# One tile ahead instead of two in steps 16 to 20: moving the sampling of a deformable convolution inside a fused loop

## The chip, the cores and the metric

The kernel runs on one core of one Trainium2 chip. The time is the device time of one execution in microseconds (us); of several runs the median is given. The engines are named as in the profile: PE is TensorE (matrix products and transposes), ACT is ScalarE, DVE is VectorE, POOL is GpSimd, SP the engine that issues most DMAs. PEld is PE's loading of weights, which overlaps its matmuls.

## What is computed

Eight images of 128 channels and 56 x 56 pixels, all in fp32, go through two layers. The reference, cut to what matters:

```python
# layer 0: deformable 3x3 convolution on the group-normalised image
offset = conv2d(gn(x), offset_w) + offset_b          # 18 numbers per pixel
p = pixel + tap + offset                             # 9 sampling points per pixel
x_off = g_lt*gather(lt) + g_rb*gather(rb) + g_lb*gather(lb) + g_rt*gather(rt)
x = x + conv2d(x_off, conv_w, stride=3)
# layer 1: causal attention and a sparse feed-forward over the 3136 tokens
t = to_tokens(x)
q, k, v = ln(t) @ Wq.T, ln(t) @ Wk.T, ln(t) @ Wv.T
t = t + softmax(causal(q @ k.T * 128**-0.5)) @ v
probs = softmax(ln(t) @ gate_w.T + gate_b, axis=tokens)   # 64 experts, each takes its 8 best tokens
t = t + scatter_add(experts(pooled tokens) weighted by probs)
```

## The kernel before

**Tiles and steps.** An image is 25 tiles of 128 pixels (`TILES`; the last has 64), and the first part of the kernel is one loop over steps, one for each tile of all eight images and 16 more. `image_of(step)` gives the image b and the step s inside it, 0 to 24. Every engine has its own instruction stream, written out in advance in a fixed order, and each stream runs strictly in that order; semaphores join them.

**What one step does.** A step works on several tiles at once, at different stages:

- The samples of a tile further on. POOL gathers them (L592, nine indirect DMAs for nine taps, into a ring of five tiles, `RING`; tile t waits at L590 for PE to have transposed tile t-5). ACT multiplies the first value of each tap by its weight (L620, nine instructions in three pieces of three, `scale_first`), DVE multiplies the second and adds (L889, nine, `add_second`).
- The convolution of tile `step`. PE transposes the nine sample blocks (L1201, three pieces, each waiting for DVE's piece), ACT copies them (`keep_samples`, L625), PE multiplies with the weights (L1209), DVE adds the result to the tokens (L1005).
- The attention scores of tile step-6 (PE L1227, DVE L901), the exponential of tile step-7 (ACT L721), its transposes (PE L1236), ACT's copies of these (`keep_prob`, L639) and the product with the values (PE L1250), and the closing of tile step-8 (DVE L934). A tile attends to the tiles before it, so this work grows with the tile's number. The scores and the products are cut into chunks of 512 keys.
- Extra work, given by a table `MISC` of (s, place, what, image, number): keys, values and queries, the gate's logits, the next image's offsets. At s = 17 the query of four tiles is made in the middle of the attention part (PE L1136, ACT L662). At s of 13, 13, 14, 16 and 17 DVE computes the next image's sampling positions (`INDEX`).

**Order inside a step.** On PE: L1201 for this step's tile, up to three chunks of scores, extra work, L1209, the transposes and products of the attention with further extra work between. On ACT: the exponential, the copies of the samples, extra work, the first copies of the transposed probabilities, and then the scaling of the tiles ahead (L620): one piece behind each further copy where the attended tile has three chunks or more, the rest behind the last. On DVE: closing the old tile, the scores, L1005, and then L889 for the tiles ahead.

**How far ahead.** `ahead(step)` says how many tiles beyond its own have been sampled when the step ends (1: just the tile that the next step needs): `sampled_by(step)`, their number, is step + 1 + `ahead(step)`, and `sample_pieces(step)` lists the pieces of the tiles from `sampled_by(step - 1)` up to that. With a constant `ahead` one tile is sampled in each step; where it falls by one a step samples nothing, and where it rises by one a step samples two. Before the change it is 1 in image 0 up to s = 20, and otherwise 3 for s of 5 to 9, and 2.

A second part of the kernel, behind the loop, runs the experts and writes the output.

Of the kernel before, what the change touches and what calls it, by code (L numbers as in the profile page):

```python
# [99 lines left out]
               ("turn", 1), ("rows", 5), ("rows", 6), ("setup", 0), ("chunk", 2), ("chunk", 3), ("turn", 2), ("turn", 3),  # L100
               ("chunk", 4), ("chunk", 5), ("turn", 4), ("turn", 5), ("chunk", 6), ("turn", 6))
LOAD_STEP = 15
AHEAD_THREE, BACK_TO_TWO, AHEAD_TWO = 5, 10, 21


def misc_at(step, place):
# [76 lines left out]
def ahead(step):  # L183

    b, s = divmod(step, TILES)
    if b == 0 and s < AHEAD_TWO:
        return 1
    if AHEAD_THREE <= s < BACK_TO_TWO:
        return 3
    return 2  # L190


def sampled_by(step):

    return min(ALL, step + 1 + ahead(step)) if step >= 0 else 1
# [1433 lines left out]
```

How the kernel before makes its waits and increments, by code:

```python
    def __call__(self, sem, n):  # L271
        if n > self.seen.get(sem, 0):
            self.eng.wait_ge(sem, n)
            self.seen[sem] = n
# [1093 lines left out]
        @block.gpsimd  # L1368
        def _(pool):
            pool.memset(pooled_t[:, 0:E // 2, :], 0.0).then_inc(padded, 1)
            for r in range(2):
                pool.memset(act_h[r][:], 0.0).then_inc(padded, 1)
            for k in range(TURN_PIECES):
                if k >= STAGES:
                    pool.wait_ge(res_tp, units_of(k - STAGES)[-1] + 1)
                b, h = divmod(k, 2)
                n0, n1 = (0, HALF * PER) if h == 0 else (HALF * PER, TILES)
                pool.dma_start(stage[k % STAGES][:, 0:(n1 - n0) * C].rearrange("p (t c) -> p t c", c=C),
                               t2_dram[b][:, n0:n1, :]).then_inc(stage_in[k % STAGES], 16)
            pm_rows = pm_dram.rearrange("(p h) e n -> p (h e) n", h=2)
            for k in range(TURN_PIECES, TURN_PIECES + 2):
                n0, n1 = HALVES[k - TURN_PIECES]
                pool.wait_ge(res_tp, units_of(k - STAGES)[-1] + 1)
                pool.dma_start(stage[k % STAGES][:, 0:n1 - n0], pm_rows[0][:, n0:n1])\
                    .then_inc(stage_in[k % STAGES], 16)
# [1 line left out]
        @block.sync  # L1388
# [5 lines left out]
            for k in range(ROUNDS):  # L1394
                if WSLOTS <= k + 2 < ROUNDS:
                    sp.wait_ge(first_mm, k + 2 - WSLOTS + 1)
                    load_experts(sp, k + 2, 1, w1, w2, shared, w_in)
```

## Time and profile before

| | |
|---|---|
| time, median of 3 runs | 2724.02 us (2723.86 to 2730.18) |
| the profiled execution | 2730.18 us, span 2728.2 us |
| PE busy | 2547.9 us, 93% |
| DVE busy | 1888.0 us, 69% |
| ACT busy | 1778.7 us, 65% |
| POOL busy | 1773.3 us, 65% |
| mean granted clock of PE | 0.973 |

The span is the time from the first to the last instruction of the profiled execution. A busy PE is one that has a matmul or transpose under way. The granted clock (PEclk) is a share of full speed, which is 2.4 GHz; its other level, 0.50, is 1.2 GHz.

### The profile page before, as it was taken

What the parts mean: (1) busy time and instruction counts of PE and PEld (TensorE: products, weight loads), DVE (VectorE), ACT (ScalarE), POOL (GpSimd) and SP (SyncE); (2) the same over time, 40 slices, a digit from 0 to 9 for tenths busy, and PEclk for the clock granted to TensorE, in tenths of its full rate; (3) what the DMA queues carried; (4) which work ended last, traced back from release to release, by engine and by line L of the source; (5) the groups of instructions that cost most, each with busy time, mean ns of one, the idle gap of its engine ahead of it and who ended that gap; (6) DMA issues with size and microseconds to landing.
All of it is one profiled execution on the core that took longest, in us unless ns stands there. A gap on an engine that the chain in (4) does not pass through costs nothing. (4 is left out here: it accounts for less than half of the span.)

```text
span 2728.2 us, 53901 instructions
## 1 busy us (share of the span) xinstructions
PE 2547.9 (93%) x19262; PEld 2044.1 (75%) x19262; DVE 1888.0 (69%) x7300; ACT 1778.7 (65%) x4144; POOL 1773.3 (65%) x1831
## 2 busy tenths in 40 slices
PE   4688999999999999999999999999999998999687
PEld 3466787788878887788877887788778887787564
DVE  4456776886678767876688776877688766775425
ACT  3455667776677767677776767776777667765320
POOL 4777776777667775777677776777677776750000
PEclk8799999999999999999999999999999999999789
DMA  6354333653356334643356334634355333432299
GB/s 189 112 159 134 118 112 117 159 139 113 103 158 152 117 114 119 158 132 113 94 172 149 114 108 130 164 118 121 100 168 148 113 111 110 119 85 97 83 392 394
DMA packets 218149, 382.63 MB, mean 140 GB/s; under 512 B 43785, under 2 KB 128713, under 8 KB 216987
## 3 DMA queue, kind: packets, MB, share of 16 engines
q0 software_dynamic: 88992, 250.76, 31.6%
q1 hardware_dynamic: 126299, 113.98, 14.1%
q10 hardware_dynamic: 2592, 14.45, 1.3%
q8 instruction: 154, 2.52, 0.4%
q14 instruction: 112, 0.92, 0.1%
HBM read 316.92 MB, written 62.13 MB: 139 GB/s over the span
## 5 line engine op out<-in xcount | busy, mean ns | idle before, releaser
L592 POOL DMA_INDIRECT shared<-pair_table,idx x1800 | 1752.8, 974 | 670.8 <-issue 537.5
L1250 PEld LDWEIGHTS bank_o<-vals,prob_t 128*128 128x128 f32 x4800 | 583.9, 192 | 123.2 <-ACT prob_t L639 67.6
L1250 PE MATMUL bank_o<-vals,prob_t 128*128 128x128 f32 x4800 | 612.6, 277 | 38.3 <-ACT prob_t L639 38.3
L889 DVE SCALAR_TENSOR_TENSOR shared<-shared,wb 128x128 f32<-128x128 f32 x1800 | 514.5, 347 | 170.5 <-ACT shared L620 169.6
L639 ACT ACTIVATE prob_t<-bank_r 128x512 f32<-128x512 f32 (+2 forms) x704 | 369.8, 546 | 396.5 <-PE bank_r L1236 394.9
L620 ACT ACTIVATE shared<-shared,wa 128x128 f32<-128x128 f32 x1800 | 561.2, 391 | 65.8 <-DMA shared<-pair_table,idx 64.7
L901 DVE CUSTOM_DVE_ANT_0 prob<-bank_r,mask 128x512 f32<-128x512 f32 (+2 forms) x704 | 427.8, 624 | 239.1 <-PE bank_r L1227 220.3
L1227 PE MATMUL bank_r<-keys,qt 128*128 128x512 f32 (+3 forms) x1344 | 587.8, 554 | 0.8 <-ACT qt L662 0.3
L1209 PE MATMUL bank_r<-convw_t,smp_t 128*128 128x128 f32 x3600 | 479.5, 279 | 3.2 <-ACT smp_t L625 2.3
L1209 PEld LDWEIGHTS bank_r<-convw_t,smp_t 128*128 128x128 f32 x3600 | 443.3, 195 | 45.6 <-ACT smp_t L625 28.9
L1236 PE MATMUL bank_r<-ident,prob 128*128 128x128 f32 x2504 | 366.9, 273 | 4.1 <-ACT prob L721 4.0
L1227 PEld LDWEIGHTS bank_r<-keys,qt 128*128 128x128 f32 x1344 | 229.1, 194 | 143.3 <-issue 140.9
L721 ACT ACTIVATE prob<-prob,nmax 128x1664 f32<-128x1664 f32 (+23 forms) x200 | 325.2, 1626 | 14.8 <-DVE nmax L1019 13.5
L1236 PEld LDWEIGHTS bank_r<-ident,prob 128*128 128x128 f32 x2504 | 291.8, 141 | 19.2 <-issue 12.7
L1201 PE MATMUL bank_r<-ident,shared 128*128 128x128 f32 x1800 | 252.6, 285 | 54.2 <-DVE shared L889 54.2
L1201 PEld LDWEIGHTS bank_r<-ident,shared 128*128 128x128 f32 x1800 | 211.1, 146 | 77.7 <-DVE shared L889 67.7
L625 ACT ACTIVATE smp_t<-bank_r 128x384 f32<-128x384 f32 x600 | 249.4, 485 | 11.5 <-PE bank_r L1201 10.3
L1005 DVE TENSOR_TENSOR t<-bank_r,t 128x128 f32<-128x128 f32 x200 | 57.0, 285 | 133.9 <-PE bank_r L1209 133.9
L934 DVE SCALAR_TENSOR_TENSOR t<-bank_o,inv_total,t 128x128 f32<-128x128 f32 x192 | 67.3, 351 | 50.8 <-PE bank_o L1250 39.1
L1111 PE MATMUL bank_r<-shared,offw_t 128*32 128x448 f32 x896 | 97.9, 554 | 0.0
L1370 POOL MEMSET pooled_t<- 128x1024 f32 x1 | 1.0, 951 | 143.4 <-POOLq L330 143.4
L1132 PEld LDWEIGHTS bank_r<-wv_t,keys 128*128 128x128 f32 x400 | 54.6, 197 | 29.7 <-issue 29.7
(189 smaller groups left out, 2262.0 us busy)
## 6 DMA issues: line engine op xcount, KB each, us to landing
shared<-in_dram SPq DMA_DIRECT2D x32, 1024.0 KB, 18.0
shared<-pair_table,idx POOLq DMA_INDIRECT x1800
pair_table<-rows_out SPq DMA_DIRECT2D x112, 256.0 KB
t<-in_dram SPq DMA_DIRECT2D x48, 256.0 KB
t_dram<-t SPq DMA_DIRECT2D x48, 256.0 KB
shared<-in_dram SPq DMA_DIRECT2D x7, 1568.0 KB, 13.9
stage<-t_dram POOLq DMA_DIRECT2D x8, 832.0 KB, 7.4
pm_dram<-logit SPq DMA_DIRECT2D x8, 800.0 KB, 6.3
```

The source lines that it names most:

```text
L592: pool.indirect_dma_start(g[t % RING][:, n, :], None, pair_table[b % 2], bass.IndirectOffsetOnAxis(ap=idx[:, b % 2, i * TAPS + n:i * TAPS ...
L620: last = act.activation(first, first, ACT.Copy, scale=wa[:, b % 2, i * TAPS + n:i * TAPS + n + 1])
L625: act.activation(smp_t[p][:], ring_bank(("smp", t, p))[:, 0:3 * P], ACT.Copy).then_inc(smp_ev, 1)
L639: act.activation(prob_t[q % 3][:, 0:w], ring_bank(("prob", t, c))[:, 0:w], ACT.Copy)\
L721: act.activation(row, row, ACT.Exp, bias=nmax[r][:, 0:1], accum_out=total[r][:, 0:1])\
L889: last = dve.scalar_tensor_tensor(first, g[t % RING][:, n, C:], wb[:, b % 2, i * TAPS + n:i * TAPS + n + 1], first, ALU.mult, ALU.add)
L901: dve.tensor_tensor_reduce(prob_at(t, k0, w), ring_bank(("score", t, c))[:, 0:w], m, 1.0, NEG, ALU.add, ALU.max, cmax[t % 2][:, c:c + 1]). ...
L1201: last = pe.transpose(bank[:, n * P:(n + 1) * P], g[step % RING][:, 3 * p + n, 0:C], ident[:])
L1209: last = pe.matmul(ring_bank(("conv", step, 0))[:, 0:P], smp_t[p][:, n % 3 * P:(n % 3 + 1) * P], convw_t[:, n, :], start=(n == 0), stop=(n ...
L1227: last = pe.matmul(bank[:, 0:w], qt[k % 2][:, at:at + P], key_chunk(tb, k0, w), start=True, stop=True)
L1236: last = pe.transpose(ring_bank(use)[:, n * P:(n + 1) * P], prob_at(v, k0 + n * P, P), ident[:])
L1250: last = pe.matmul(attn_ps, prob_t[q % 3][:, n * P:(n + 1) * P], vals[:, slot(tb, at), :], start=(at == 0), stop=(at == ti))
```

## The change

In images 1 to 7, `ahead` is 1 instead of 2 for s of 16 to 20. So, counted inside the image, step 16 samples no tile where it did tile 18; steps 17 to 20 sample tiles 18 to 21 where they did 19 to 22; and step 21 samples tiles 22 and 23 where it did 23. In image 0 `ahead` was 1 there already.

```diff
-AHEAD_THREE, BACK_TO_TWO, AHEAD_TWO = 5, 10, 21
+AHEAD_THREE, BACK_TO_TWO, BACK_TO_ONE, AHEAD_TWO = 5, 10, 16, 21
...
     if AHEAD_THREE <= s < BACK_TO_TWO:
         return 3
-    return 2
+    return 1 if BACK_TO_ONE <= s < AHEAD_TWO else 2
```

Both are read by ACT's stream (`scale_first`) and DVE's (`add_second`) through `sample_pieces`. The streams of PE, POOL and SP are the same instructions in the same order.

## Rows read from the trace of the kernel before

**Rows 1.** The page's part 1: busy us (share of the span) x instructions.

```profile
PE 2547.9 (93%) x19262; PEld 2044.1 (75%) x19262; DVE 1888.0 (69%) x7300; ACT 1778.7 (65%) x4144; POOL 1773.3 (65%) x1831
```

**Rows 2.** The waits of PE, whole span: us in total, times, longest.

```profile
PE bank_r L1201 <- DVE shared L889: 54.2, 30, 13.3
PE bank_o L1250 <- ACT prob_t L639: 38.3, 27, 4.2
```

**Rows 3.** Windows: length, busy us (x instructions) per engine, PEclk; image 3, steps 15 to 21.

```profile
1159.73:1234.54 74.81, 74.69 (x524) 61.16 (x523) 57.83 (x226) 55.93 (x132) 56.84 (x60) 1.00 0.46 128
```

**Rows 4.** Windows of steps 17, 18-20, 21, 17-24: image 0, image 3; then image 1.

```profile
263.57:277.57 14.00, 12.44 (x70) 8.75 (x69) 7.45 (x26) 7.48 (x18) 10.65 (x12) 0.88 0.35 104
277.57:312.19 34.62, 34.13 (x244) 28.16 (x243) 26.40 (x106) 25.05 (x58) 26.39 (x28) 1.00 0.39 115
312.19:327.06 14.87, 13.06 (x84) 9.79 (x83) 9.43 (x34) 11.02 (x28) 11.21 (x13) 1.00 0.36 102
263.57:367.14 103.57, 99.71 (x678) 80.06 (x677) 73.63 (x290) 71.82 (x165) 78.59 (x83) 0.98 0.38 113
...
1178.36:1188.54 10.18, 10.05 (x67) 7.79 (x66) 7.09 (x28) 7.48 (x18) 7.79 (x8) 1.00 0.35 104
1188.54:1222.06 33.52, 33.52 (x244) 28.23 (x243) 26.24 (x109) 25.06 (x58) 25.49 (x27) 1.00 0.37 112
1222.06:1234.54 12.48, 12.48 (x84) 9.82 (x83) 6.80 (x25) 8.51 (x19) 9.43 (x11) 1.00 0.37 106
1178.36:1274.62 96.26, 96.14 (x675) 79.21 (x674) 70.71 (x283) 69.32 (x156) 73.05 (x77) 1.00 0.38 113
572.81:669.08 96.27, 96.15 (x675) 79.22 (x674) 70.55 (x284) 69.31 (x156) 73.07 (x77) 1.00 0.38 113
```

**Rows 5.** Timeline of image 3, step 17 into 18: start us, us; ACT, DVE, PE.

```profile
1180.58 0.60 ACT L662 ACTIVATE qt<-bank_r 128x512 f32<-128x512 f32 x1 [1.10 <-PE bank_r L1136]
1181.08 2.73 ACT L620 ACTIVATE shared<-shared,wa 128x128 f32<-128x128 f32 x9
...
1182.08 2.63 DVE L889 SCALAR_TENSOR_TENSOR shared<-shared,wb 128x128 f32<-128x128 f32 x9 [2.85 <-ACT shared L620]
...
1181.94 1.15 PE L1201 MATMUL bank_r<-ident,shared 128*128 128x128 f32 x9
1182.92 2.74 PE L1227 MATMUL bank_r<-keys,qt 128*128 128x512 f32 x6
```

**Rows 6.** Timeline of PE, image 0, step 17 into 18.

```profile
268.52 0.55 PE L1201 MATMUL bank_r<-ident,shared 128*128 128x128 f32 x3 [0.91 <-DVE shared L889]
...
270.65 4.44 PE L1227 MATMUL bank_r<-keys,qt 128*128 128x512 f32 x6
```

**Rows 7.** Timeline of step 21 into 22: image 0's ACT and PE, image 3's ACT.

```profile
317.42 4.49 ACT L620 ACTIVATE shared<-shared,wa 128x128 f32<-128x128 f32 x15
...
324.31 0.94 PE L1209 MATMUL bank_r<-convw_t,smp_t 128*128 128x128 f32 x6 [0.95 <-ACT smp_t L625]
...
1227.29 1.85 ACT L620 ACTIVATE shared<-shared,wa 128x128 f32<-128x128 f32 x6
```

**Rows 8.** Window behind image 0's wait at step 18.

```profile
270.80:274.20 3.40, 3.40 (x6) 1.34 (x5) 2.06 (x8) 1.19 (x4) 2.52 (x3) 0.50 0.30 90
```

**Rows 9.** Windows of step 12: image 2, image 3.

```profile
823.29:832.62 9.33, 8.80 (x69) 7.42 (x70) 6.97 (x27) 6.17 (x14) 7.23 (x7) 1.00 0.59 150
1125.31:1136.24 10.93, 10.46 (x69) 8.65 (x70) 7.07 (x27) 6.11 (x14) 8.50 (x9) 0.84 0.61 150
```

**Rows 10.** Image 7, step 19 on ACT and PE; windows of steps 19-20, images 7 and 3.

```profile
2404.84 0.98 ACT L620 ACTIVATE shared<-shared,wa 128x128 f32<-128x128 f32 x3 [2.21 <-DMA shared<-pair_table,idx]
...
2406.04 0.49 PE L1250 MATMUL bank_o<-vals,prob_t 128*128 128x128 f32 x2 [0.87 <-ACT prob_t L639]
...
2402.42:2425.98 23.56, 22.69 (x163) 18.70 (x162) 16.62 (x67) 17.04 (x40) 17.82 (x19) 1.00 0.50 117
1199.63:1222.06 22.43, 22.43 (x163) 18.63 (x162) 16.89 (x68) 17.09 (x40) 16.95 (x19) 1.00 0.35 103
```

## The prediction

> **What bounds the kernel now.** I read the page's table of engines first [rows 1]: the reader is to see that PE is busy 93% of the span. So the kernel is bound by TensorE, and an edit to the order of work on ScalarE (ACT) and VectorE (DVE) can only matter through what PE waits for. The list of PE's waits comes next [rows 2]: 54.2 us for the samples that DVE finishes (L889) and 38.3 us for ACT's copies of the transposed probabilities (L639). The first of the two is what the edit touches, since it decides how early a tile's samples are made.
>
> A total doesn't say where the waits lie, so I cut the span into steps. One step of the loop has one L1005 on DVE, the addition that takes the convolution's result; from L1005 to L1005 is the length of a step (image 3, step 17, begins at 1178.36). Between L1005 of step 15 and that of step 22 of image 3, 74.81 us, PE is busy for 74.69 us: it waits for 0.12 us [rows 3]. That is the whole stretch that the edit reorders. Nothing is to be won there.
>
> Now image 0. Its `ahead` is 1 for all steps before 21, and the edit makes steps 16 to 20 of images 1 to 7 the same. From step 17 on, the two programs then handle the same tiles at the same steps: one tile ahead at 17 to 20, and two tiles (22 and 23) at step 21. So the trace of before already holds a run of what the changed images will do, and the work of PE there is the same (678 and 675 records) [rows 4]. Image 0 takes 103.57 us from step 17 to the end of the image. Image 1 takes 96.27 and image 3 96.26, and images 2, 4, 5 and 6 lie within 0.06 of these. The difference, 7.30 us, is what the whole prediction rests on.
>
> **The change part by part.** It adds and removes no instruction. In each of images 1 to 7, tile s+2 is no longer sampled at step s but at s+1, for s of 16 to 20, so step 21 does tiles 22 and 23, where it did 23 alone. One tile costs ACT nine L620, 2.73 us, and DVE nine L889, 2.63 us [rows 5]. No DMA is issued later: GpSimd's gathers wait for L1201 of five tiles before, not for L620 or L889. Image 0 and the second part of the kernel are untouched.
>
> *Step 16: what is freed.* ACT has 2.7 us less and DVE 2.6 us less to do. PE waited for neither (0.12 us in the seven steps [rows 3]), so this is worth nothing. Nor does it give step 17 a lead. At step 17 ACT copies the query before it scales, and that copy waits 1.10 us for PE's query product; the scaling starts right behind it, at 1181.08 [rows 5]. So ACT is already level with PE there, and the freed time at step 16 can't bring tile 18's samples forward.
>
> *Step 17 into 18: the first new wait.* In image 3, DVE's nine additions of step 17 run from 1182.08 for 2.63 us, and PE reaches the transposes of its next tile at 1181.94 [rows 5]. Before, that tile was ready since step 16. After, it is the one being added: its last piece is there at about 1184.7, and three transposes of it remain (0.4 us), so PE leaves for the scores (L1227) at about 1185.2 in place of 1182.92, 2.2 us later. Image 0 shows the same: its step 17 takes 14.00 us against 10.18, 3.82 more, of which 1.60 are a fall of the clock (below) and 2.22 this wait. PE idles 14.00 - 12.44 = 1.56 us in that window [rows 4], the first 0.91 us of it for DVE L889 [rows 6]; the rest of the 2.22 is the transposes done piece by piece.
>
> *Steps 18 to 20.* By the windows of image 0 against image 3: 34.62 - 33.52 = 1.10 us in the three steps [rows 4]. What hides most of the sampling there is the attention work behind the convolution, which grows with the step.
>
> *Step 21 into 22: the second new wait.* Two tiles are due in one step. Image 0 takes 14.87 us against 12.48, 2.39 us more. PE idles 14.87 - 13.06 = 1.81 us of it [rows 4], 0.95 us for ACT's copy of the samples (L625) [rows 7], the rest for DVE. ACT there does fifteen L620 in a row (4.49 us), so its exp and its copies are late; in image 3 it does six (1.85 us) [rows 7]. Queued behind the scaling on ACT are exactly these two, and PE's convolution waits for the second.
>
> *The clock.* In image 0, right behind the wait of step 18, the granted clock is 0.50 for 3.40 us, the 1.2 GHz level, while six matmuls (L1227) take 4.44 us instead of 2.74 [rows 5, 6, 8]. Behind the wait of step 22 no such drop shows (the window of step 21 to 22 has 1.00 [rows 4]). The price of one fall is in images 2 and 3: the same step 12 takes 9.33 us at full clock and 10.93 at a mean of 0.84, 1.60 us more [rows 9]. PE idles about 0.5 us of that step in both (8.80 of 9.33, 10.46 of 10.93), and over images 1 to 6 the clock fell there in two, 3 and 4. So 7.30 us of image 0 are 5.7 us of lateness (2.22 + 1.10 + 2.39 = 5.71) and one fall of 1.6. How many falls come is open: none at least, 14 at most (two waits in each of seven images). By image 0 it is one of two, by the shorter waits of step 12 one of three. I take 6 of 14, 9.6 us. The Trainium skill ("TensorE: Matmul & The Clock Gate", section "HAM oscillation") lays the fall to long idle gaps, far above the ones here; by it these waits would cost no clock, and the sum would be 2763. The trace doesn't agree: it shows the clock at 0.50 behind 1.56 us of idle time in pieces, the longest of 0.91 [rows 4, 6, 8].
>
> *Image 7: a small gain.* GpSimd is late there. At step 19 ACT waits 2.21 us for tile 21's gather, and PE 0.87 us for ACT's copy queued behind it. Steps 19 and 20 take 23.56 us there, against 22.43 in image 3 [rows 10]. After the change tile 21 is sampled at step 20, some 10 us after it has landed, and no other wait stands behind it, so 1.1 us come back.
>
> The sum: 7 x 5.7 = 39.9, less 1.1, plus 9.6 for the clock, 48.4 us. The profiled execution took 2730.18 us (span 2728.2), so its like would take 2778.6. The median of the three runs is 2724.02, and on it the sum gives 2772.4. I predict 2772.
>
> Nothing gives the time back. From step 22 on PE is busy throughout in images 1 to 6, and image 0 is no faster at steps 22 to 24 than the others for having been late. The next image begins with the same `ahead`, and image 1 behind image 0 has the same steps as the others.
>
> **The rivals.**
>
> *No loss of clock.* The waits come, but none lets the clock fall: 2724.0 + 38.8 = 2762.8. For it: image 0's wait at step 22, with 1.81 us of idle time and a clock of 1.00 [rows 4]. Against: step 18 of image 0. Chance 0.13. The Trainium skill's rule on the clock, named above, would come out here too.
>
> *A fall behind nearly every new wait.* 38.8 + 14 x 1.6 = 61.2, 2785. For it: each of the new waits holds three times the idle time of step 12, at which the clock fell in two of six. Chance 0.09.
>
> *Only one of the two waits.* If the freed time at step 16 did carry over to step 17, so that tile 18 were ready, steps 18 and 19 would be free as well: 7 x 2.39 - 1.1 = 15.6, 2740, and with three falls 2744. If it is the wait at 22 that fails to come, 7 x 3.3 - 1.1 = 22, 2746, with three falls 2751. Against both: ACT waits for PE at step 17, and ACT's and DVE's instruction order at these steps is image 0's own. Chance 0.09.
>
> *Not slower.* PE would have to be held up today at steps 15 to 21 by the sampling itself, so that the freed 2.7 us at step 16 reaches it. The row allows 0.12 us per image, 0.8 in seven; with image 7's 1.1 us and both falls at step 12 gone by luck (3.2) that is 5.1 us, 2719, within 0.3%. It decides from 1.2 us per image on, ten times what PE idles there; and tile 18's samples would have to be ready in time besides. Chance 0.06.
>
> That the edit has no effect is excluded: for images 1 to 7 the tile made at each of these steps changes.
>
> **How the numbers follow.** The forecast, some falls and both waits, has 0.63, and 2772 is its time; its own range, 2 to 11 falls, is 2766 to 2780. A difference under 0.3%, 8.2 us here, can't be told from none. The range of 2755 to 2787 takes in no falls and falls throughout, with two microseconds beyond, and below reaches toward the case of one wait; the cases left outside hold some 0.16. Slower 0.94: all but the last rival. Same 0.04, faster 0.02.
>
> **What would show it.** Images 1 to 6 of the changed kernel: step 16 as before (8.7 us); step 17 at 12.4 (14.0 with a fall), 18 to 20 together at 34.6, 21 at 14.9. PE's waits for L889 grow from 54.2 us [rows 2] by 7 x 3 to about 75, and its waits for L625 by 7 x 0.95 = 6.7. PE's busy time grows only by slower matmuls. ACT's wait of 2.21 us in image 7 is gone. I am wrong if step 17 stays near 10.2 us: then something brings the samples forward that I don't see. I am wrong on the clock if the total misses 38.8 + 1.6 per fall counted in the trace.

## The result: slower, and the profile after

The changed kernel takes 2767.26 us (median of 4 runs, 2759.89 to 2781.64) against 2725.12 us: a ratio of 1.0152, 95% interval 1.0117 to 1.0187. The prediction was 2772, within 2755 to 2787. The runs of the changed kernel differ by 22 us, those of before by 6. Four more executions of the changed kernel, the profiled one among them, took 2761.01, 2761.67, 2763.84 and 2770.85 us. The median of all eight is 2762.8, so the 2767.26 leans on how the four fell out, while the lowest, 2759.89, is a firmer mark.

The profiled execution took 2761.01 us, span 2759.0, which is 30.8 us more than before. PE's part of the page and its first waits:

```profile
PE 2556.5 (93%) x19262; PEld 2042.3 (74%) x19262; DVE 1890.7 (69%) x7300; ACT 1777.5 (64%) x4144; POOL 1768.3 (64%) x1831
```

```profile
PE bank_r L1201 <- DVE shared L889: 73.0, 79, 13.3
PE bank_o L1250 <- ACT prob_t L639: 35.9, 26, 4.2
...
PE bank_r L1209 <- ACT smp_t L625: 8.7, 9, 1.2
```

The last of these was, in the kernel before:

```profile
PE bank_r L1209 <- ACT smp_t L625: 2.3, 2, 1.4
```

Against [rows 2] PE waits 18.8 us more for DVE's samples, in 79 places where there were 30, and 6.4 us more for ACT's copy of the samples (L1209). Both are near what was forecast, 21 and 6.7. Now the windows of image 3: steps 16, 17, 18 to 20, 21, and 17 to 24; then 17 to 24 of image 1.

```profile
1175.58:1184.09 8.51, 8.51 (x62) 7.08 (x61) 6.08 (x21) 4.49 (x8) 6.68 (x7) 1.00 0.47 142
1184.09:1196.40 12.31, 10.74 (x70) 8.16 (x69) 7.18 (x26) 7.47 (x18) 9.26 (x11) 1.00 0.36 100
1196.40:1231.01 34.61, 34.12 (x244) 28.16 (x243) 26.52 (x106) 25.03 (x58) 26.37 (x28) 1.00 0.40 114
1231.01:1245.88 14.87, 13.06 (x84) 9.80 (x83) 9.44 (x34) 11.01 (x28) 11.22 (x12) 1.00 0.38 104
1184.09:1285.96 101.87, 98.01 (x678) 79.48 (x677) 73.40 (x290) 71.76 (x165) 77.19 (x82) 1.00 0.39 113
...
569.60:671.47 101.87, 98.01 (x678) 79.47 (x677) 73.09 (x291) 71.78 (x165) 77.34 (x81) 1.00 0.39 113
```

In [rows 4] the same stretches took 10.18, 33.52, 12.48 and 96.26 us. The changed images look like image 0 of before: 12.31 (14.00 there, with a fall of the clock, that is a short stretch at a granted clock of 0.50), 34.61, 14.87, and PE idle for 1.57 us of step 17 and 1.81 us of step 21. PE as it goes from step 17 to the samples of tile 18, where the first new wait is:

```profile
1186.41 1.72 PE L1250 MATMUL bank_o<-vals,prob_t 128*128 128x128 f32 x14
1189.04 0.55 PE L1201 MATMUL bank_r<-ident,shared 128*128 128x128 f32 x3 [0.91 <-DVE shared L889]
1189.92 0.55 PE L1201 MATMUL bank_r<-ident,shared 128*128 128x128 f32 x3 [0.33 <-DVE shared L889]
1190.79 0.55 PE L1201 MATMUL bank_r<-ident,shared 128*128 128x128 f32 x3 [0.33 <-DVE shared L889]
```

The three pieces arrive one by one. In [rows 5] this was one run of nine transposes without a gap. At the end of step 21, in ACT and PE:

```profile
1236.24 4.48 ACT L620 ACTIVATE shared<-shared,wa 128x128 f32<-128x128 f32 x15
1240.62 2.00 ACT L721 ACTIVATE prob<-prob,nmax 128x2048 f32<-128x2048 f32 x1
...
1238.20 0.55 PE L1201 MATMUL bank_r<-ident,shared 128*128 128x128 f32 x3 [0.55 <-DVE shared L889]
1239.06 0.55 PE L1201 MATMUL bank_r<-ident,shared 128*128 128x128 f32 x3 [0.31 <-DVE shared L889]
1239.44 2.74 PE L1227 MATMUL bank_r<-keys,qt 128*128 128x512 f32 x6
1243.13 1.05 PE L1209 MATMUL bank_r<-convw_t,smp_t 128*128 128x128 f32 x7 [0.95 <-ACT smp_t L625]
```

ACT scales fifteen in a row and then computes the exponential, and PE's convolution waits 0.95 us for the copies behind them, as in [rows 7].

Image 7, step 17 and steps 19 to 20:

```profile
2406.95:2420.95 14.00, 12.43 (x70) 8.75 (x69) 6.43 (x23) 7.47 (x18) 10.65 (x12) 0.88 0.37 105
2433.04:2455.60 22.56, 22.56 (x162) 18.52 (x162) 16.84 (x68) 17.00 (x40) 17.08 (x19) 1.00 0.48 116
```

Step 17 is the only step of the changed stretch with a fall in this execution (mean clock 0.88, 14.00 us). Steps 19 and 20 take 22.56 us, 1.00 less than in [rows 10]: the wait for the gather is gone.

So the sum closes. From the first L1005 of an image to that of the next it is 307.2 to 307.3 us in images 1 to 6; before, it was 301.9 to 302.0 in images 1, 2, 5 and 6, which had no fall of the clock: 5.3 us an image. Seven images give 37.3, less 1.0 in image 7: 36.3, and 2724 + 36.3 = 2760, the time of the fastest runs (2759.89 and, below, 2760.48). What a run has above it goes, below, with a lower mean clock. The two profiled executions differ by less, 30.8 us, and that closes too: images 1 to 6 give 28.5 (before, images 3 and 4 had a fall of 1.7 each), image 7 gives 6.4 (with falls at steps 12 and 17 that it did not have), and image 0 and the second part of the kernel, which the edit leaves alone, are 2.9 and 1.1 shorter.

### The profile page after: what moved, and what is told of

Its sections match the earlier page's. It is cut to its first block and busy times, and to the rows that moved or that the text cites. A ratio compares the mean times of both kernels' runs of the same rounds, so it can differ in the third digit from the quotient of the medians.

```text
span 2759.0 us, 53901 instructions
## 1 busy us (share of the span) xinstructions
PE 2556.5 (93%) x19262; PEld 2042.3 (74%) x19262; DVE 1890.7 (69%) x7300; ACT 1777.5 (64%) x4144; POOL 1768.3 (64%) x1831
## 5 line engine op out<-in xcount | busy, mean ns | idle before, releaser
L1209 PE MATMUL bank_r<-convw_t,smp_t 128*128 128x128 f32 x3600 | 478.5, 279 | 8.7 <-ACT smp_t L625 8.7
L1209 PEld LDWEIGHTS bank_r<-convw_t,smp_t 128*128 128x128 f32 x3600 | 443.6, 195 | 49.6 <-ACT smp_t L625 28.0
L1201 PE MATMUL bank_r<-ident,shared 128*128 128x128 f32 x1800 | 262.0, 286 | 73.1 <-DVE shared L889 73.0
L625 ACT ACTIVATE smp_t<-bank_r 128x384 f32<-128x384 f32 x600 | 248.8, 484 | 11.8 <-PE bank_r L1201 10.9
L1005 DVE TENSOR_TENSOR t<-bank_r,t 128x128 f32<-128x128 f32 x200 | 57.1, 286 | 154.1 <-PE bank_r L1209 154.1
L934 DVE SCALAR_TENSOR_TENSOR t<-bank_o,inv_total,t 128x128 f32<-128x128 f32 x192 | 67.3, 350 | 51.4 <-PE bank_o L1250 39.8
```

The lines of the kernel that those rows point to most:

```text
L625: act.activation(smp_t[p][:], ring_bank(("smp", t, p))[:, 0:3 * P], ACT.Copy).then_inc(smp_ev, 1)
L1201: last = pe.transpose(bank[:, n * P:(n + 1) * P], g[step % RING][:, 3 * p + n, 0:C], ident[:])
L1209: last = pe.matmul(ring_bank(("conv", step, 0))[:, 0:P], smp_t[p][:, n % 3 * P:(n % 3 + 1) * P], convw_t[:, n, :], start=(n == 0), stop=(n ...
```

## The experiments

All ratios are to the kernel before, run on the same chip; the times beside them are medians.

**The changed kernel once more.** No edit.

> The changed kernel once more, as the measure for the three beside it. My theory: two waits in each of images 1 to 7 (5.3 us an image by the trace of the changed kernel) and, behind some of them, falls of the clock of 1.6 us each, so a median of 2760 to 2775 and single runs that differ by up to 20 us, with the mean clock lower in the longer runs. A rival, that the spread comes from elsewhere (DMA, start of the run), expects long runs at an unchanged mean clock.

Measured: 2769.87 us (2760.48 to 2778.18, 5 runs), ratio 1.0164 (1.0137 to 1.0191). The mean clock of the five is 0.977, 0.974, 0.973, 0.971 and 0.970 in the order of their times. The profiled one, 2769.87 us, has falls at step 17 of images 3 to 6 and at step 12 of images 4 to 6, none behind step 21. Image 3, step 17, and image 4, step 12:

```profile
1184.96:1198.97 14.01, 12.44 (x70) 8.76 (x69) 7.41 (x27) 7.48 (x18) 10.65 (x12) 0.88 0.37 106
1442.92:1453.75 10.83, 10.43 (x69) 8.64 (x70) 7.06 (x27) 6.04 (x14) 8.39 (x9) 0.84 0.60 151
```

14.01 us against 12.31, so 1.70 for a fall at step 17; 10.83 against 9.33, 1.50, at step 12. Images 1 to 6 together take 1855.4 us here, with seven falls, and 1843.5 in the execution shown above, with none: 11.8 us, 1.7 each, with the same waits in both. (The 1.50 is the part of a fall that lies inside the window of step 12.) Outside these images the two differ too: image 0, which is the same program in both, is 1.0 us longer here, and image 7, which has no fall at steps 12 and 17 here, 3.2 us shorter. The spread goes with the clock: from the shortest run to the longest, 17.7 us apart, the mean clock falls by 0.007, and 0.007 of 2768 us is, as an estimate, 19 us. The rival, long runs at an unchanged clock, is refuted.

**One tile ahead from step 18 only.**

```diff
-AHEAD_THREE, BACK_TO_TWO, BACK_TO_ONE, AHEAD_TWO = 5, 10, 16, 21
+AHEAD_THREE, BACK_TO_TWO, BACK_TO_ONE, AHEAD_TWO = 5, 10, 18, 21
```

> One tile ahead only at steps 18 to 20 of images 1 to 7: step 18 samples nothing, step 21 still does two tiles. My theory (the cost is the wait at each end): no wait at 18, 0.2 us at 20, 2.39 us at 22, so 7 x 2.6 = 18, less 1.1 in image 7, and some 3 falls: 2746, of which step 17 is back at 10.2 us and step 21 stays at 14.9. Rival one, the cost goes with the number of steps that are one tile ahead (three of five): step 21 would be shorter too, 3/5 of the loss. Rival two, all of it is the tight supply at 17 to 19: 2730.

Measured: 2742.58 us (2741.01 to 2745.16), ratio 1.0064 (1.0051 to 1.0078). Image 3, steps 17, 18 to 20, 21:

```profile
1183.04:1193.27 10.23, 10.11 (x68) 7.85 (x67) 7.07 (x28) 7.48 (x18) 7.84 (x8) 1.00 0.36 104
1193.27:1226.96 33.69, 33.69 (x244) 28.20 (x243) 23.98 (x99) 22.67 (x49) 25.59 (x27) 1.00 0.39 111
1226.96:1241.84 14.88, 13.07 (x84) 9.80 (x83) 9.44 (x35) 11.02 (x28) 11.22 (x13) 1.00 0.38 107
```

Step 17 is back, 18 to 20 cost 0.2 us, and step 21 costs all of its 2.4 us. The length of the stretch one tile ahead is not what is paid for. The loss hangs on which steps have the new order.

**The double step at 18 instead of 21.**

```diff
-    return 1 if BACK_TO_ONE <= s < AHEAD_TWO else 2
+    return 1 if BACK_TO_ONE <= s < 18 else 2
```

> One tile ahead only at steps 16 and 17: step 18 samples two tiles in place of step 21. My theory: the first wait stays (1.9 us), and the second moves to step 18 into 19, where it is 0.9 us for DVE and about 1 us for ACT's copy of the samples behind 5.4 us of scaling; step 21 is back at 12.5 us. 7 x 3.8 = 27, less 1.1, and some 4 falls: 2757. Rival, a double step costs nothing if it is early: 7 x 1.9 = 13, 2739 with falls.

Measured: 2754.84 us (2750.94 to 2755.08, 4 runs), ratio 1.0109 (1.0094 to 1.0125). Image 3, steps 17, 18 to 20, 21:

```profile
1182.00:1194.31 12.31, 10.74 (x70) 8.17 (x69) 7.18 (x27) 7.48 (x18) 9.26 (x11) 1.00 0.36 105
...
1194.31:1229.65 35.34, 34.22 (x244) 28.11 (x243) 28.73 (x116) 27.67 (x67) 26.80 (x29) 1.00 0.40 114
1229.65:1242.14 12.49, 12.49 (x84) 9.83 (x83) 6.80 (x26) 8.51 (x19) 9.44 (x11) 1.00 0.38 106
```

Step 17 pays as before, 18 to 20 pay 1.8 us, and step 21 nothing. The second loss follows the double step, and the rival that an early one is free falls. I had expected 2757.

**ACT scales ahead of the query's copy at step 17.**

```diff
                     if c == 1:
+                        while b and s == 17 and pieces:
+                            scale_first(*pieces.pop(0))
                         for use in misc_at(step, "M"):
                             keep_misc(use)
```

> The changed kernel, but at step 17 of images 1 to 7 ACT scales tile 18 ahead of copying the query, for which it waits on PE. My theory: ACT's place in the order sets the first wait; scaling starts 1.7 us earlier, at the end of the last copy of the probabilities, so PE's wait at step 18 shrinks from 1.6 us of idle time to a few tenths: 7 x 1.5 = 10 us less than the changed kernel beside it, and fewer falls. Rival: DVE's own additions, or the query's copy that is now late for the scores of step 18, hold PE for as long, and the time stays.

Measured: 2750.4 us (2747.84 to 2753.36), ratio 1.0091 (1.0078 to 1.0105): 19.5 us less than the changed kernel beside it. Step 17 is 10.60 us in all seven images, 1.71 less, 12 us in seven. ACT and PE at its end in image 3:

```profile
1182.01 2.73 ACT L620 ACTIVATE shared<-shared,wa 128x128 f32<-128x128 f32 x9
1184.63 0.58 ACT L662 ACTIVATE qt<-bank_r 128x512 f32<-128x512 f32 x1
...
1183.02 1.72 PE L1252 MATMUL bank_o<-vals,prob_t 128*128 128x128 f32 x14
1184.59 0.82 PE L1203 MATMUL bank_r<-ident,shared 128*128 128x128 f32 x6
1185.70 0.55 PE L1203 MATMUL bank_r<-ident,shared 128*128 128x128 f32 x3 [0.30 <-DVE shared L891]
```

The scaling now starts 1.0 us ahead of PE's last products (L1252 here), with the query's copy behind it, and PE waits 0.30 us for one piece in place of 1.57 us for three. This profile has no fall at step 17, though it has them at step 12 in images 2 to 6. The first wait is set by ACT's place in the order.

Whether it is this wait that brings the falls at step 17, one profile can't show, since images 1 to 6 of the changed kernel's first profile have the wait and no fall. All fourteen profiles of this study together do. PE has the wait of 1.57 us there in 50 images, and the clock fell in 13 of them; it has less than 0.4 us of idle time in 62, and the clock fell in none. Step 12 of images 1 to 6 says the same. With the old idle time, 1.1 us in steps 11 and 12 together, the clock fell there in 11 of 54 images; in the three kernels below in which PE is never idle in these steps it fell in none of 18; and in the two below with 2.8 to 3.0 us of idle time in step 11 it fell in 9 of 12.

**PE kept at work while it waits.**

```diff
+                def fill(bank, n):
+                    for _ in range(n):
+                        pe.transpose(bank[:, 0:P], ident[:], ident[:])
...
+                    if b and i in FILL:          # {18: (7, 2, 2), 22: (0, 4, 2)}
+                        free_ring(use)
+                        fill(bank, FILL[i][p])
                     after(sampled, PIECES * step + p + 1)
...
+                    if b and i == 22 and p == 0:
+                        free_ring(("conv", step, 0))
+                        fill(ring_bank(("conv", step, 0)), 8)
                     after(smp_ev, PIECES * step + p + 1)
```

> The changed kernel, with transposes of the identity that nothing reads put into PE's new waits of images 1 to 7: 7, 2 and 2 ahead of the three pieces at step 18, 4 and 2 ahead of the second and third at step 22, 8 ahead of the convolution of step 22. They keep PE at work while it would wait, and shorten no wait. My theory (the falls at step 17 come from the idle time, the lateness does not): no fall behind step 18 in the profile, steps 17 and 21 at 12.3 to 12.5 and 14.9 us, a median of 2757 to 2763 against 2767 to 2770 of the changed kernel, and the longest run well under 2778; falls at step 12 remain. Rival, the falls have nothing to do with the idle time: still falls at step 17 and runs up to 2780.

Measured: 2761.01 us (2760.65 to 2763.06, 4 runs), ratio 1.0137 (1.0121 to 1.0152). Image 3, steps 17 and 21, and PE at the end of step 17 (L1198 is the filling):

```profile
1186.06:1198.37 12.31, 11.94 (x81) 9.32 (x80) 7.18 (x27) 7.48 (x18) 9.26 (x11) 1.00 0.35 102
1232.99:1247.86 14.87, 14.59 (x98) 11.37 (x97) 9.46 (x34) 11.02 (x28) 11.21 (x13) 1.00 0.36 104
```

```profile
1189.93 0.93 PE L1198 MATMUL bank_r<-ident 128*128 128x128 f32 x7
1191.00 0.55 PE L1209 MATMUL bank_r<-ident,shared 128*128 128x128 f32 x3
1191.39 0.38 PE L1198 MATMUL bank_r<-ident 128*128 128x128 f32 x2
1191.88 0.55 PE L1209 MATMUL bank_r<-ident,shared 128*128 128x128 f32 x3
```

The steps are as long as without the filling, 12.31 and 14.87, since the samples are no earlier; PE is idle for 0.37 and 0.28 us in place of 1.57 and 1.81. The longest run is 15 us below the longest of the changed kernel, and the shortest is the same. The profile has no fall at step 17. It has none at step 12 either, which the filling doesn't touch, so a single profile would not show this; the case rests on the four runs, which lie within 2.4 us, against 18 and 22 us of the two sets of the unfilled kernel. Of that kernel's thirteen runs five took no more than the longest of these four, 2763.06, so four of four would come by chance about once in 45. That the filling keeps the falls away is likely by this, and not shown.

**The double step at step 0 of the next image.**

```diff
-    return 1 if BACK_TO_ONE <= s < AHEAD_TWO else 2
+    return 1 if BACK_TO_ONE <= s else 2
```

> The changed kernel, with the double step moved from step 21 (12.5 us) to step 0 of the next image (14.8 us): one tile ahead at all steps from 16 on. My theory (a double step costs what its length and its copies can't hide): the second wait of 2.39 us shrinks, to between 0 and 1.5 us; steps 22 to 24 with one tile ahead cost nothing or a few tenths, as step 20 did. So 7 x (1.9 + 1.1 + 0.5) less 1.1: 2748, with falls at step 17 up to 2755. Rival, any double step costs the same 2.4 us: as the changed kernel, 2765.

Measured: 2761.89 us (2752.11 to 2762.14, 4 runs), ratio 1.0126 (1.0108 to 1.0145). I had expected 2748 to 2755. Image 3, step 21, and step 0 of image 4:

```profile
1232.86:1246.53 13.67, 12.80 (x84) 9.87 (x83) 7.16 (x26) 8.51 (x19) 10.32 (x12) 1.00 0.38 106
1286.65:1302.59 15.94, 15.06 (x101) 11.96 (x100) 10.05 (x37) 12.24 (x31) 12.02 (x13) 1.00 0.35 105
```

Step 21 keeps 1.2 us of its loss, with one tile to scale; step 0 gains 1.15 us (15.94 for 14.79). In sum that is the same 2.4 us. So the second loss is two: tile 22 made just ahead of its use costs 1.2 us at step 21 (PE waits 0.57 and 0.30 us for DVE), and a double step costs 1.2 us, even in a step that is 2.3 us longer. There PE waits for the copy of the samples:

```profile
1299.83 0.38 PE L1209 MATMUL bank_r<-convw_t,smp_t 128*128 128x128 f32 x1 [0.88 <-ACT smp_t L625]
```

**At step 22 ACT copies the samples ahead of the exponential.**

```diff
-                samples_first = step < ALL and chunks_in(step - LAG_S) == 1
+                samples_first = step < ALL and (chunks_in(step - LAG_S) == 1 or (b > 0 and s == 22))
```

> The changed kernel, but at step 22 of images 1 to 7 ACT copies the samples (L625) ahead of the exponential (L721, 2.2 us with its read-out). My theory after the run with the late double step: the second loss of 2.4 us is two losses of 1.2, one because tile 22 is made just ahead of its use, one because the copies of the samples stand behind the second tile's scaling and the exponential. The second of them goes: step 21 at 13.7 us for 14.87, the wait for L625 gone, 7 x 1.2 = 8 us less than the changed kernel: 2753 to 2770 by the falls, median near 2760. Rival: the exponential is then late for PE's transposes, and the time stays.

Measured: 2759.55 us (2754.8 to 2761.43, 4 runs), ratio 1.0128 (1.0112 to 1.0143). Step 21 of image 3, and PE's new wait:

```profile
1227.68:1241.91 14.23, 13.01 (x84) 9.90 (x83) 9.43 (x34) 11.02 (x28) 10.88 (x12) 1.00 0.35 104
```

```profile
1240.55 0.66 PE L1236 MATMUL bank_r<-ident,prob 128*128 128x128 f32 x4 [0.36 <-ACT prob L721]
```

The wait for L625, 0.95 us, is gone, and a wait of 0.36 us for the exponential has come: 14.23 us for 14.87, 0.64 and not 1.2. In seven images that is 4.5 us. The medians (2759.55 against 2767.26 and 2769.87, or 2762.8 of the eight runs) can't confirm it, since falls move them by as much; this profile has three at step 17.

**From the other side: two waits of PE that the kernel before does have.** At steps 12 and 13 ACT scales between the two copies of the probabilities, and PE waits for the second. First try, both copies and the extra work's copies ahead of the scaling:

```diff
-                early = chunks_in(v) >= 3
+                early = chunks_in(v) >= 3 or (b > 0 and chunks_in(v) == 2)
```

> The kernel before the change, with another order on ACT where the attended tile has two chunks (steps 11 to 14 of images 1 to 7): the second copy of the probabilities ahead of the scaling, not behind it. If what counts is which wait of PE an edit reaches, then PE's waits for L639 of 1.09 us (step 12) and 0.93 us (step 13) go, 7 x 2.0 = 14 us, and with them the falls of the clock at step 12: 2708 to 2712. Rival: the samples, now some 0.5 to 1 us later on ACT and DVE, or the next exponential hold PE instead: no change, 2724.

Measured: 2759.66 us (2751.1 to 2764.54), ratio 1.0129 (1.0109 to 1.0148). ACT and PE in image 3, steps 11 and 12:

```profile
1125.34 0.54 ACT L648 ACTIVATE offs<-bank_r 128x448 f32<-128x448 f32 x1 [2.68 <-PE bank_r L1116]
...
1129.85 1.60 PE L1209 MATMUL bank_r<-convw_t,smp_t 128*128 128x128 f32 x12 [1.24 <-ACT smp_t L625]
...
1137.13 0.62 PE L1128 MATMUL bank_r<-ident,vals 128*128 128x128 f32 x3 [1.68 <-DVE vals L982]
```

ACT waits 2.68 us for PE's offset product before it copies it, and the scaling, the exponential and the copies of the samples stand behind; PE then waits 1.24 us for these and 1.68 us for DVE. The two waits that I was after are gone, and larger ones are in their place; at step 13 there are two more, 0.98 us for the copies of the samples and 1.95 us for DVE's closing of the tile (L934). My expectation was wrong by 50 us, because it counted the copy and not what was queued with it.

**The same, with step 10's first copy ahead of the gate's exponentials (L737).**

```diff
+                if s == 10 and chunks_in(v):
+                    keep_prob(v, 0)
                 if 0 <= b - 1 < B:
...
-                if chunks_in(v):
+                if s != 10 and chunks_in(v):
                     keep_prob(v, 0)
```

> The same, and at step 10 ACT makes the first copy of the probabilities ahead of the gate's two exponentials (L737, 2.6 us with their read-outs), behind which PE waits 1.36 us in images 1 to 6 and 3.2 us in image 7. If only PE's waits count: a further 8 to 10 us, so 2699 to 2702. Rival: DVE waits for those exponentials and passes the lateness on; no further gain.

Measured: 2754.33 us (2749.24 to 2755.72, 4 runs), ratio 1.0106 (1.009 to 1.0121). Step 10 takes 9.6 to 9.7 us in images 1 to 6 for 11.0. In image 7 it takes 6.0 for 10.1, and step 19 takes 15.8 for 12.2: ACT waits there for the gather. The expected 2699 to 2702 stood on the same error as the run above. Against that run this one is 5.3 us shorter where 8 to 10 were expected, and the two intervals overlap, so the gain shows in the windows and not in the times.

**Only the copy of the probabilities ahead, and only at steps 12 and 13.**

```diff
+                both = b > 0 and s in (12, 13) and chunks_in(v) >= 2
+                if both:
+                    keep_prob(v, 1)
                 while pieces and not early:
                     scale_first(*pieces.pop(0))
-                if chunks_in(v) >= 2:
+                if chunks_in(v) >= 2 and not both:
                     keep_prob(v, 1)
```

> The kernel before the change; at steps 12 and 13 of images 1 to 7 ACT makes the second copy of the probabilities ahead of the scaling, and the scaling stays ahead of the extra work's copies (in the run that put both copies first, ACT waited 2.7 us for PE's offset product before it scaled, and the samples and DVE came late). My theory: the scaling is 0.7 us later only, PE's waits of 1.09 and 0.93 us go and no new one comes: 7 x 1.9 = 13 us, 2710 to 2713. Rival: DVE, which scales behind ACT, is full at these steps and passes even 0.7 us on to PE: 2720 to 2735.

Measured: 2719.09 us (2714.91 to 2725.33, 10 runs) against 2724.83, ratio 0.9979 (0.9969 to 0.9989). Image 3, steps 12, 13 and 14:

```profile
1122.19:1130.34 8.15, 8.15 (x65) 6.77 (x65) 6.97 (x28) 6.17 (x14) 6.32 (x7) 1.00 0.46 128
1130.34:1142.22 11.88, 10.78 (x81) 8.67 (x81) 10.55 (x33) 9.66 (x28) 9.22 (x9) 1.00 0.90 144
1142.22:1154.12 11.90, 11.90 (x112) 10.05 (x109) 10.61 (x48) 5.47 (x12) 9.08 (x10) 1.00 0.57 156
```

Step 12 gains 1.2 us (9.33 without a fall in [rows 9]) and PE is never idle in it. Step 13 loses 1.0 us to a new wait for DVE's closing of the tile (L934, which is L937 in this kernel), and step 14 gains 0.7:

```profile
1140.49 1.13 PE L1253 MATMUL bank_o<-vals,prob_t 128*128 128x128 f32 x8 [1.10 <-DVE t L937]
```

I had expected 2710 to 2713, and the rival 2720 to 2735; the median lies between, and each had a part of it.

**Both orders.** The last edit and that of step 10.

> The same, with step 10's first copy of the probabilities ahead of the gate's exponentials, which took 1.27 us off step 10 of images 1 to 6 when tried with the other order. In image 7 the time saved came back at step 19, where ACT waits for a gather. My theory: 6 x 1.27 = 7.6 us less than the run beside it, 2702 to 2706. Rival: DVE gets the exponentials late at step 11 and gives it back: no difference to the run beside it.

Measured: 2713.76 us (2708.73 to 2715.02) against 2724.83, ratio 0.9952 (0.9938 to 0.9966): faster than both the kernel before and the changed one, but not the 2702 to 2706 that I expected. Images 1 to 6 take 299.8 us each. Image 7 gives its part back: its step 10 is 4.1 us shorter, and at step 13 ACT waits for a gather.

```profile
2292.57:2298.52 5.95, 5.95 (x45) 4.96 (x42) 5.40 (x29) 5.74 (x16) 4.43 (x6) 1.00 0.64 181
2317.57:2334.95 17.38, 10.28 (x59) 7.52 (x58) 5.94 (x24) 6.74 (x19) 13.12 (x15) 0.80 0.65 125
```

```profile
2325.45 2.73 ACT L620 ACTIVATE shared<-shared,wa 128x128 f32<-128x128 f32 x9 [7.07 <-DMA shared<-pair_table,idx]
```

**One tile ahead where the gather is late.** In the last kernel, and in image 7 alone:

```diff
-    return 2
+    return 1 if b == B - 1 and s >= 13 else 2
```

> The kernel with the two other orders on ACT, and in image 7 alone one tile ahead from step 13 to the end, with no double step. Image 7 is where the gathers are late: in the run with the two orders ACT waits 7.1 us for one at step 13 and the step takes 17.4 us. My theory: being one tile ahead pays only where the gather, not the scaling, is late. Steps 13 and 19 lose their waits for the gather (about 8 us), and the price of one tile ahead is 1.9 us at step 18, 1.1 at 18 to 20, 1.2 at 21, and some 2 us at the short steps 14 to 16: 2 us less in all, 2711 to 2713. Rival: PE then waits for the same gathers itself, a step later, and the time stays or is longer.

Measured: 2710.32 us (2707.59 to 2712.71, 6 runs) against 2723.68, ratio 0.9951 (0.9939 to 0.9964). Beside 0.9952 that is no difference that these runs can tell. In the profiles image 7 is 283.9 us to its last L1005, against 284.7; step 13 takes 8.47 us for 17.38, and steps 16 to 18, 20 and 21 together are 6.9 us longer. The waits for the gather are exchanged for waits for the scaling.

## Why the prediction was right, and where it missed

*PE is the bound, and steps 15 to 21 hold nothing to win.* Right. PE was idle for none of step 16 before and after. Step 16 is 8.51 us for 8.73, but that is the mark that moved, not PE: DVE reached L1005 late in the kernel before, right behind its scores, and has to wait for PE after the change.

*Image 0 shows the changed images.* Right: 12.4, 34.6 and 14.9 us were forecast, and 12.3, 34.6 and 14.87 measured in all of images 1 to 6.

*The first wait: 2.22 us.* Too large by 0.3. The windows of steps 16 and 17 together, image 3, before and after:

```profile
1169.63:1188.54 18.91, 18.79 (x129) 15.09 (x128) 15.44 (x56) 14.03 (x34) 14.45 (x15) 1.00 0.39 115
```

```profile
1175.58:1196.40 20.82, 19.25 (x130) 15.24 (x129) 13.26 (x47) 11.96 (x26) 15.95 (x17) 1.00 0.40 117
```

20.82 - 18.91 = 1.91 us. Of the 0.31 too much, 0.22 comes from comparing step 17 alone, whose start in the kernel before was a late L1005, and 0.09 from taking a fall at 1.60 where one at step 17 costs 1.70. Nor is the 1.91 all idle time: PE idles 1.57 us where it had idled 0.12 (18.91 - 18.79), and is busy for 0.46 us more. This is the mis-sized term: 5.7 us an image, measured 5.3, and 39.9 us in seven images, measured 37.3. That ACT's order sets this wait was right: with the scaling ahead of the query's copy step 17 is 1.71 us shorter.

*The second wait: 2.39 us.* The size was right (14.87 us for 12.48), its cause only half. I laid it to the two tiles in one step and what is queued behind. The late double step shows 1.2 us of it without a second tile. The same run refuted my expectation of 2748 to 2755, in which a longer step hides a double one.

*The clock.* That falls would come and what one costs was right (1.60 forecast; 1.70 and 1.50). Where they come was half wrong: I put them behind the waits of steps 18 and 22, two an image. Behind that of step 18 they came, in some images. Behind that of step 22 none came in any profile. What else came was at step 12, whose wait is old: over images 1 to 6 there were seven falls in one execution, four of them at step 17, and none in another. The number was high for the median: 2767.26 - 2725.12 = 42.1 us, less 36.3, leaves 5.8 us, three to four falls more than before, where I took six; by the median of all eight runs it leaves 1.3 us, less than one. So the 2772 came within 5 us of the median with two errors that added up, 2.6 us for the first wait and some 4 for falls, and a count of falls, 6 of 14, that nothing in the trace of before could fix. That the number is no further off is partly luck. The Trainium skill ("TensorE: Matmul & The Clock Gate", section "HAM oscillation") lays falls to long gaps. By that no wait here would cost clock, and the sum would be 2760. Five of the eight runs are within 4 us of that. But a step with idle pieces of 0.91, 0.33 and 0.33 us had a fall in four images of seven in one execution, so short gaps do cost clock here.

*Image 7: 1.1 us back.* Right: 1.0.

*The rivals.* No loss of clock (2763) is as near to the times as my own number, by the median of all eight runs nearer; what refutes it are the falls in the traces. A fall behind nearly every wait (2785) lies beyond the longest run, 2781.64. Only one of two waits, and not slower, did not come about.

What stays open: what decides in which executions, and in which images, the clock falls. In the repeat it fell at step 17 in four successive images, after two with the same waits and the same lengths and no fall. Idle time at the place or shortly ahead of it was there each time at these two steps, and the 62 images without it had no fall at step 17, but it doesn't decide by itself.

## What to carry to other kernels

Where one part of a loop already runs in the order that an edit would give to the rest, its windows are the best estimate of the result; but take the cut at an instruction of the engine that bounds the kernel, or over two steps together, since a mark on another engine may itself be late. A margin on a producer that is never waited for can cost nothing to keep and something to give up: here one tile less of it cost 1.5%, for a gain of 1 us in the one image whose gathers were late. Before moving an instruction ahead on an in-order engine, list what it waits for, as well as what waits for it: the same idea made the kernel 1.3% slower with the wrong neighbour moved along, and with it left in place, together with one more such copy, 0.5% faster.

## What the hardware showed that I had not expected

Idle time on PE has a second price. With the same waits the same kernel took 2760.48 to 2778.18 us, by a granted clock of 0.50 (1.2 GHz) in some images and not in others; a fall cost 1.5 to 1.7 us, as much as the wait that came ahead of it. It came in 13 of 50 images with 1.57 us of idle time in three pieces at steps 17 to 18, and in none of 62 without. With PE kept busy on transposes that nothing reads, four runs lay within 2.4 us. And 1.8 us of idle time in three pieces at steps 21 to 22 brought no fall in any profile.
